# Graph stages of a fused kernel: the stage order of all five engines' tables set anew

### What does this kernel compute?

```python
x = x + _L0_gnn_ref(_layernorm(x), adj, ...)      # phase "gnn"
x = x + _L0_ffn_ref(_layernorm(x), ...)           # phases "slc", "hyd", "dt", "gate"
x = x + _L1_gnn_ref(_layernorm(x), adj, ...)      # phase "att"
x = x + _L1_ffn_ref(_layernorm(x), ...)           # recurrence(), untouched by the change
...
# _L1_gnn_ref: attention over the graph
h = feat @ W
logits = swap(h @ a_1) + h @ a_2 + (h @ a_12) @ swap(h)
e = where(adj > 0, leaky_relu(logits, 0.2), -9e15)
return elu(feat @ W_1 + (softmax(e) @ feat) @ W_2)
```

### What does the change do?

The strings of ORDER are written anew for SyncE, TensorE, ScalarE, VectorE and GpSimd. No stage is added or taken away, and no stage's code or waits are changed. Some stages now carry a "+" and stand at the head of a table where they stood at the end without it; that alone moves the line between two turns. On VectorE, `slc.inverse3` and `att.out` change sides in this way, and operations whose operands are both in SBUF (`att.mask`, `hyd.activate_bc`, `att.masked0`, `att.masked1`) stand at other places among those that read PSUM.

```diff
--- before.py
+++ after.py
@@ -149,33 +149,33 @@
 
 ORDER = {engine: [(*stage.rstrip("+").split("."), int(stage.endswith("+"))) for stage in stages.split()] for engine, stages in {
     "sync": """
-        gnn.stats att.stats dt.decay_out dt.decay_in att.add""",
+        gnn.stats att.add+ att.stats dt.decay_out dt.decay_in""",
     "tensor": """
-        hyd.out+ hyd.squares+ slc.pooled1+ hyd.token_rows+ slc.states+ hyd.add+ slc.statesT+ slc.sharesT0+
-        hyd.project_bc hyd.project_x0 slc.sharesT1+ hyd.project_x1 slc.sharesT2+ slc.sharesT3+ hyd.project_x2
-        slc.norm att.norm hyd.project_x3 slc.logits0 att.bilinear dt.turn gnn.norm slc.logits1 att.values0
-        att.values1 att.logits0 gate.project0 gnn.hidden0 slc.logits2 gnn.hidden1 hyd.cb att.logits1 slc.logits3
-        gate.project1 gnn.messages0 att.weights0 gate.project2 gate.project3 hyd.transpose slc.pooled0
-        att.weights1 gnn.messages1 hyd.y att.out""",
+        slc.pooled0+ att.weights1+ gnn.messages1+ hyd.y+ att.out+ hyd.out+ hyd.squares+ slc.pooled1+
+        hyd.token_rows+ slc.states+ hyd.add+ slc.statesT+ slc.sharesT0+ gnn.norm hyd.project_bc slc.sharesT1+
+        slc.sharesT2+ hyd.project_x0 slc.sharesT3+ slc.norm hyd.project_x1 hyd.project_x2 slc.logits0 att.norm
+        dt.turn hyd.project_x3 slc.logits1 att.bilinear att.values0 gnn.hidden0 att.values1 att.logits0
+        slc.logits2 gnn.hidden1 slc.logits3 hyd.cb att.logits1 hyd.transpose gnn.messages0 gate.project0
+        att.weights0 gate.project1 gate.project2 gate.project3""",
     "scalar": """
-        hyd.transpose+ att.exp1+ att.weights0+ att.weights1+ slc.logits3+ hyd.gated+ hyd.out+ slc.pooled0+
-        slc.pooled1+ att.elu+ hyd.spread0+ hyd.spread1+ slc.statesT+ hyd.conv_bc slc.sharesT0+ dt.exp
-        slc.sharesT1+ slc.sharesT2+ slc.sharesT3+ slc.norm att.norm hyd.activate_bc gnn.adjacency hyd.conv_x
-        dt.decay att.bilinear gnn.norm slc.logits0 att.values0 att.values1 hyd.activate_x att.logits0
-        gnn.hidden0 slc.logits1 gnn.hidden1 hyd.cb att.exp0 att.logits1 slc.logits2 gate.z""",
+        att.exp1+ att.weights0+ att.weights1+ slc.logits3+ hyd.gated+ hyd.out+ att.elu+ slc.pooled0+
+        slc.pooled1+ hyd.spread0+ hyd.spread1+ slc.statesT+ gnn.adjacency slc.sharesT0+ hyd.conv_bc
+        slc.sharesT1+ dt.exp slc.sharesT2+ slc.sharesT3+ slc.norm dt.decay att.norm gnn.norm hyd.activate_bc
+        hyd.conv_x att.bilinear att.values0 slc.logits0 gnn.hidden0 att.values1 hyd.activate_x att.logits0
+        slc.logits1 gnn.hidden1 hyd.cb att.exp0 att.logits1 slc.logits2 hyd.transpose gate.z""",
     "vector": """
-        att.negative+ slc.inverse3+ gnn.degree1+ gnn.inverse1+ gnn.scale1+ gnn.mixed1+ hyd.squares+ gnn.add+
-        gnn.stats att.elu+ att.add+ slc.norms+ slc.inverse_norms+ slc.states+ slc.stats slc.moments slc.var
-        gnn.moments gnn.var hyd.add+ slc.rows att.stats gnn.rows att.moments dt.raw att.var dt.neg hyd.tap_bc1
-        dt.den dt.inv dt.s dt.s2 dt.series0 att.rows dt.series1 hyd.tap_bc0 dt.series2 dt.series3 att.mask
-        dt.series4 dt.series5 dt.series6 dt.log dt.sum dt.a hyd.activate_bc slc.max0 hyd.tap_x1 slc.minus_max0
-        slc.max1 hyd.tap_x0 slc.minus_max1 slc.sum0 hyd.activate_x att.leaky0 slc.inverse0 att.masked0
-        att.minus_max0 slc.max2 hyd.scan_bw hyd.skip hyd.scan_fw slc.minus_max2 slc.sum1 att.leaky1 gnn.degree0
-        slc.inverse1 att.masked1 gnn.inverse0 att.minus_max1 hyd.mix_fw gnn.scale0 slc.max3 gnn.mixed0 gate.z
-        hyd.mix slc.minus_max3 slc.sum2 hyd.gated slc.inverse2 att.inverse slc.sum3 att.out""",
+        gnn.degree1+ gnn.inverse1+ gnn.scale1+ att.out+ hyd.squares+ att.negative+ gnn.mixed1+ gnn.add+
+        gnn.stats att.elu+ gnn.moments att.add+ gnn.var slc.norms+ slc.inverse_norms+ slc.states+ slc.stats
+        slc.moments slc.var gnn.rows hyd.add+ att.stats att.moments att.var slc.rows dt.raw dt.neg att.rows
+        dt.den hyd.tap_bc1 dt.inv dt.s dt.s2 dt.series0 dt.series1 dt.series2 dt.series3 dt.series4 dt.series5
+        dt.series6 dt.log hyd.tap_bc0 dt.sum dt.a slc.max0 att.mask slc.minus_max0 slc.max1 hyd.activate_bc
+        hyd.tap_x1 slc.minus_max1 hyd.tap_x0 slc.sum0 hyd.activate_x slc.inverse0 att.leaky0 slc.max2
+        att.masked0 hyd.scan_bw hyd.skip att.minus_max0 slc.minus_max2 slc.sum1 gnn.degree0 slc.inverse1
+        gnn.inverse0 hyd.scan_fw att.leaky1 gnn.scale0 slc.max3 att.masked1 att.minus_max1 hyd.mix_fw gnn.mixed0
+        gate.z hyd.mix slc.minus_max3 slc.sum2 hyd.gated slc.inverse2 att.inverse slc.sum3 slc.inverse3""",
     "gpsimd": """
         slc.logits1+ hyd.diag+ hyd.mix_bw+ slc.logits2+ hyd.mix_diag+ slc.logits3+ hyd.square_halves+
-        hyd.square_sum+ slc.pooled0+ hyd.squares+ hyd.bias slc.stats gnn.stats att.stats dt.starts_bw
+        hyd.square_sum+ slc.pooled0+ hyd.squares+ gnn.stats hyd.bias slc.stats att.stats dt.starts_bw
         dt.starts_fw""",
 }.items()}
 LAG = {"gnn": 0, "slc": 1, "hyd": 2, "dt": 2, "gate": 2, "att": 3}
```

### What did one profiled run look like?

One profiled execution on the slowest core, in us unless ns is written; L12 is line 12 of the kernel. 1 busy time (PEld: TensorE's weight loads), 2 busy tenths in 40 slices (PEclk: granted clock), 3 DMA queues, 4 the chain that ended last, 5 costly groups with the idle time before them and its releaser, 6 DMA issues. The chain is left out here.

```text
span 1288.8 us, 33809 instructions
## 1 busy us (share of the span) xinstructions
PE 1099.9 (85%) x10145; PEld 839.4 (65%) x10145; DVE 946.7 (73%) x3723; ACT 547.2 (42%) x1883; POOL 335.5 (26%) x348
## 2 busy tenths in 40 slices
PE   5488999999999999999999997478888888788785
PEld 2367778778877878877887776345555555555553
DVE  1377988898898899889889865256666666666665
ACT  0134554554454455445445443233333333333333
POOL 1124434433433443443343332000000000000000
PEclk9999999999999999999999998689999999999998
DMA  8201021011101102101110101000000000000000
GB/s 252 83 17 51 18 59 41 17 58 43 46 26 58 41 17 58 41 21 53 57 42 18 43 26 42 9 21 18 20 20 17 20 20 18 18 20 19 18 20 14
DMA packets 55878, 48.31 MB, mean 37 GB/s; under 512 B 6391, under 2 KB 50683, under 8 KB 55836
## 3 DMA queue, kind: packets, MB, share of 16 engines
q1 hardware_dynamic: 49940, 39.64, 10.7%
q10 hardware_dynamic: 5896, 8.15, 2.0%
HBM read 39.12 MB, written 8.65 MB: 37 GB/s over the span
## 5 line engine op out<-in xcount | busy, mean ns | idle before, releaser
L1786 PEld LDWEIGHTS bank<-h_parts,v_rec 128*128 128x128 bf16 x2304 | 75.1, 96 | 177.7 <-DVE h_parts L1661 177.6
L1786 PE MATMUL bank<-h_parts,v_rec 128*128 128x32 f16 x2304 | 100.1, 178 | 89.5 <-DVE h_parts L1661 89.3
L1770 PE MATMUL bank<-v_rec 128*128 128x384 bf16 x759 | 165.5, 327 | 0.0
L1358 PE MATMUL bank<-statesT,w_in 128*128 128x128 f32 x1152 | 153.2, 278 | 4.7 <-ACT statesT L988 4.7
L1358 PEld LDWEIGHTS bank<-statesT,w_in 128*128 128x128 f32 x1152 | 142.0, 193 | 16.9 <-issue 9.5
L1733 POOL TENSOR_TENSOR rstd<-var,root 128x1 f32<-128x1 f32 x64 | 34.6, 540 | 398.1 <-DVE var L1628 398.1
L1706 ACT ACTIVATE factor<-bank 128x32 f32<-128x32 f32 x256 | 51.1, 200 | 203.5 <-PE bank L1791 203.5
L1655 DVE TENSOR_TENSOR_SCAN cell<-factor,addend 128x64 f32<-128x64 f32 x256 | 74.8, 292 | 73.8 <-ACT addend L1708 61.2
L1191 POOL TENSOR_TENSOR shares<-expo,ssum 128x512 f32<-128x512 f32 x64 | 71.9, 1125 | 190.3 <-DVE ssum L704 190.3
L1661 DVE TENSOR_TENSOR h_parts<-o_gate,tanh_c 128x32 f16<-128x32 f32 x256 | 49.2, 192 | 76.1 <-ACT tanh_c L1712 76.1
L1762 PE MATMUL bank<-rowsT,u_rec 128*128 128x128 f32 x384 | 91.4, 322 | 0.4 <-ACT rowsT L1700 0.4
(11 more groups left out here) (229 smaller groups left out, 2576.9 us busy)
## 6 DMA issues: line engine op xcount, KB each, us to landing
dec<-decay_scratch SPq DMA_DIRECT2D x32, 261.0 KB, 3.9
adj_a<-in_adj SPq DMA_DIRECT2D x16, 512.0 KB, 3.7
adj_t<-in_adj SPq DMA_DIRECT2D x16, 512.0 KB, 4.4
x_scratch<-X SPq DMA_DIRECT2D x32, 128.0 KB, 1.9
x_in<-x_scratch SPq DMA_DIRECT2D x64, 64.0 KB, 1.8
out<-x_out SPq DMA_DIRECT2D x64, 64.0 KB
w_in<-in_in_wT ACTq DMA_DIRECT2D x1, 2336.0 KB, 14.0
w_out<-in_hy_out_wT ACTq DMA_DIRECT2D x1, 1024.0 KB, 11.8
```

The source lines that it names most:

```text
L1358: last = T.matmul(psum[:, (j % KT) * 128:(j % KT + 1) * 128], w["in"][:, k, j * 128:(j + 1) * 128], statesT[:, k, :], start=(k == 0), stop ...
L1770: T.matmul(bank[6][:, C:4 * C], w["v"][:, 0, 0:F], w["v"][:, n, :], start=True, stop=True)
L1786: T.matmul(gates[q % 2][g][:, k * B:(k + 1) * B], w["v"][:, share, g * F:(g + 1) * F], h_parts[:, 0, :], start=False, stop=True, skip_grou ...
```

### What were the times without the change?

| | |
|---|---|
| time, median of 3 | 1291.03 us |
| the profiled execution's own time | 1290.61 us |
| its span | 1288.8 us |
| PE busy over the span | 1099.9 us (85%) |
| DVE | 946.7 us (73%) |
| ACT | 547.2 us (42%) |
| POOL | 335.5 us (26%) |
| stages of the graphs | about the first 830 us |
| transposes of dt (`dt.turn`, once a turn, x16), first and last start | 93.2 and 773.4 us |

### What was expected?

TensorE, busy 48.25 of 50 us, was taken to bound the middle turns. From 1291 us, 15 us for the logits' wait came off and 6 us for new waits went back, giving 1282 us, range 1268 to 1294 us.

### Faster or slower?

Run time went down by 2.4%.

The kernel after takes 1261.05 us (median of 4 runs, 1259.56 to 1262.07) against 1291.41 us for the kernel before in the same comparison. The ratio is 0.9762 with a 95% interval of 0.9745 to 0.9779: 30 us or 2.4% faster.

A forecast was written before the change was run, and what follows sets the result against it.

The forecast's parts named there:

- "Faster": Whole kernel: faster by over 0.2% was given a chance of 0.62, with 1282 us predicted.
- VectorE's regained time: The 64x128 activation, 1.06 us beside GpSimd's 2.12 us of seeds, gets time back; counts only where a wait ends on VectorE.
- only one of the places: VectorE's 64x128 activation, 1.06 us beside GpSimd's seeds, now to stand behind three other operations.
- The term for the wait of the attention logits: Logits wait 1.17 us a turn for ScalarE's values copy; copying values0 ahead of the exponential wins 15 us.
- The bound: Middle turns: TensorE busy 48.25 of 50 us, so only about 1.75 us of waits, plus something at pipeline ends, can be won.
- The 6 us taken back for new short waits: Less work between last gate projection and y, and between project_bc and dt transpose, makes new TensorE waits costing 6 us.
- The full turns: The logits' gain was counted over some 13 full turns of about 45.3 us.
- the recurrence and the drain stay: After the turns: nothing counted for the recurrence or the drain, whose chain for the last pair stays the same.
- The other side: TensorE stands 1.5 us a turn for VectorE's chain, ending near 1295 us; slower by over 0.2% had chance 0.21.

### Why was the prediction wrong?

The main cause of the outcome: in every turn of 45.8 us VectorE stood beside GpSimd's products (a 64x128 activation took 1.06 us that takes 0.27 us alone, a negation of two columns 1.11 us in place of 0.17 us), and TensorE in the end waited for it. The new tables take most of those meetings away, which makes VectorE's busy time 3.2 us a turn shorter (41.15 to 37.98 us), and order TensorE and ScalarE such that the time reaches TensorE. Three runs carry this. Seven eighths of GpSimd's products for shares, seed, diag and mix left out, in the old order, took the turn from 45.8 to 44.66 us and the kernel to 1275.5 us. VectorE given 3.8 us a turn of reductions whose results nobody uses, in the new order, took it from 43.44 to 46.06 us and the kernel to 1302.6 us, above the 1291.4 us of before. The new tables of VectorE, GpSimd and SyncE alone, with VectorE at 38.0 us a turn but TensorE's and ScalarE's order old, took 46.0 us a turn and 1296.7 us: both are needed.

Point by point:

- "Faster" was right. The size was not: 9 us were forecast, 30 us came, outside the range of 1268 to 1294 us.
- The step that failed most was that VectorE's regained time is off TensorE's path and counts only where a wait ends on VectorE. Each microsecond of work added to VectorE in the new order cost 0.69 to 0.75 us a turn (1.63 us cost 1.22 us, 3.8 us cost 2.6 us). VectorE's 90% busy share beside TensorE's 97% was read as slack; but VectorE goes in order, and its remaining idle time is at places where it waits itself, so what it loses at one place it doesn't make up before the next result TensorE wants. The forecast also named only one of the places, the 64x128 activation; by the means its two halves give back 1.6 us a turn, and the four masked operations and two negations 1.9 us, while others got a little longer.
- The term for the wait of the attention logits was 1.17 us a turn, 15 us in all, and was to come from the order on ScalarE. With ScalarE's copy of the values alone moved ahead of the exponential the wait vanished and 3.3 us were won (1288.0 us); the wait had gone to the attention weights, behind VectorE's maxima. With seven eighths of GpSimd's products left out first, the same move won 0.60 us a turn. And with ScalarE's and TensorE's order old and the other three new, the matmuls' wait for the values was gone as well: the engine at the end of the named wait, ScalarE, was late because VectorE was.
- The bound, TensorE's 1.75 us of idle time in 50 us (1.6 us a turn), was too small: the turn lost 2.36 us, 1.61 us of TensorE's idle time and 0.75 us of its busy time. The weight loads' idle time fell by 2.4 us a turn, and that was the measure to take.
- The 6 us taken back for new short waits did not come; no matmul waits for an engine in the middle turns. The full turns were counted as 13; all 15 distances shrank, by 33.1 us together, less 3.7 us for a later start.
- Right was that the recurrence and the drain stay: 515.4 and 514.6 us from the last dt transpose to the end.
- The other side, TensorE standing 1.5 us a turn ahead of the dt transpose and of y, did not happen: the dt transpose ran without a wait in the middle turns.

Taken in this order, the 2.36 us are 1.14 us for the products cut (VectorE's stalls, with GpSimd's results earlier too), 0.60 us for ScalarE's copy moved on top, and 0.62 us that are left. In another order the parts differ, as ScalarE's copy alone won 0.22 us. The change keeps the products, and VectorE is 0.7 us a turn longer in it than with them cut in the same order; that costs 0.06 us of the turn.

The last part was not run by itself. With the old TensorE order, the products cut and ScalarE's copy moved, TensorE's matmuls still wait 0.32 us a turn for `statesT`, where the new table has the gnn transposes in between. Its weight loads wait 0.54 us a turn for `statesT` and 0.64 us for ScalarE's copy of the hidden product; the kernel after has none of these waits. That the new order is what removes them is read from the tables and the traces, not shown by a run.

### What carries over to other kernels?

An engine that is busy for 90% of a turn beside one at 97% can be on the path: add a known cost to it and see what the turn does. Look for one instruction with two durations (0.27 and 1.06 us here) and for the neighbour that makes the difference; where VectorE reads and writes SBUF, that neighbour can be a GpSimd product, and a subtraction that reads PSUM, which kept its 0.68 us, was the better one to put beside it. When orders of several engines are changed together, judge them together: against the kernel before, the new tables of VectorE, GpSimd and SyncE with the old partners were 0.4% slower, and VectorE's old one with the new partners 9.7% slower, where all together are 2.4% faster.

### What was not expected of the hardware?

How long VectorE stands did not follow its own size: 128x2 elements took 1.11 us beside a product and 0.17 us alone, 64x128 took 1.06 and 0.27 us. GpSimd can be the one that stands, as the kernel after shows beside a scan of VectorE:

```profile
410.28 1.24 DVE L842 TENSOR_TENSOR_SCAN seed<-dec,seed 128x520 f32<-128x520 f32 x1
410.33 2.03 POOL L1191 TENSOR_TENSOR shares<-expo,ssum 128x512 f32<-128x512 f32 x1
```

The same product takes 1.04 us elsewhere in that turn. One operation of VectorE that reads PSUM was not held: the subtraction of the slice maxima takes 0.69 us inside a product of the kernel after, and all 64 of its executions took 664 to 693 ns, in the kernel before, in the one after and with the products cut.

```profile
408.18 1.04 POOL L1218 TENSOR_TENSOR diag<-consts,skip 128x512 f32<-128x512 f32 x1 [2.05 <-DVE skip L832]
408.24 0.69 DVE L687 TENSOR_TENSOR expo<-bank,smax 128x512 f32<-128x512 f32 x1
```

The mean of the shares' product rose from 1129 to 1289 ns with the change and that of the seeds from 1085 to 1296 ns, while that of diag fell from 1902 to 1044 ns. So some meetings were not removed and fall to GpSimd, whose busy time in all did not grow (18.2 us a turn in place of 18.5 us).

With VectorE's old table in the new order, where TensorE stood 5.5 us a turn, the granted clock of the middle turns was 0.90 in place of 1.00, so part of the turns ran at the 1.2 GHz level. A wait of that length cost more than itself there: eight matmuls of the projection behind it took 1.92 us, and 1.06 us ahead of it in the turn.

```profile
385.25 1.06 PE L1358 MATMUL bank<-statesT,w_in 128*128 128x128 f32 x8
...
415.92 1.11 PE L1271 MATMUL bank<-consts,rows_gnn 128*128 128x128 f32 x4 [5.52 <-DVE rows_gnn L609]
416.83 1.92 PE L1358 MATMUL bank<-statesT,w_in 128*128 128x128 f32 x8
```
